# Counting the scores that reach the sixteenth: one burst on VectorE against four comparisons there and sums on GpSimd

## What was changed

The count is taken apart. VectorE still compares a unit's candidates with the bounds, but two tiles at a time, in four instructions of 128x256 that stand between the maxima of the next unit's quarters 4 to 7; for the last unit all four follow its bounds. GpSimd multiplies the last candidate of each piece by 17 and adds the 128 marks of each tile in halves, seven additions, where VectorE had a sum, a maximum and a weighted addition. VectorE waits for GpSimd's sums one unit later, and at the end of the attention. Apart from this, 14 products without a use are put on TensorE at the start, while the weights of the modulation are awaited; they read a constant that VectorE sets first.

```diff
@@ -238,7 +240,7 @@
 
     def load_constants():
         s, other = semaphores()
-        loaded, cond_loaded, silu_done, mod_ready, biased, ident_cast, cleared = [s.take() for _ in range(7)]
+        loaded, cond_loaded, silu_done, mod_ready, biased, ident_cast, cleared, mean_set = [s.take() for _ in range(8)]
         with nc.Block() as block:
             @block.sync
             def _(sp):
@@ -260,7 +262,7 @@
             @block.vector
             def _(dve):
 
-                dve.memset(mean_w[:, :], 1.0 / D)
+                dve.memset(mean_w[:, :], 1.0 / D).then_inc(mean_set, 1)
                 dve.memset(words(k_room[96:128, :]), TWO_ONES)
                 dve.memset(values[:, :, :], 1.0)
                 dve.memset(ones16[:, :], 1.0)
@@ -291,6 +293,10 @@
 
             @block.tensor
             def _(pe):
+                pe.wait_ge(mean_set, 1)
+                halves = mean_w[:, :].bitcast(BF16)[:, 0:P]
+                for _ in range(14):
+                    pe.matmul(ps[:, 7, :], halves, halves.unsqueeze(1).to_broadcast([P, 4, P]), start=True, stop=True)
                 pe.wait_ge(cond_loaded, 48)
                 pe.wait_ge(silu_done, 1)
                 for c in range(M.n):
@@ -1237,7 +1243,7 @@
         neg_loaded = s.take(2)
         (st_ready, below_done, lowered, exp_done, dve_weighed, pv_done, a_ready, max_done, small, bounded, counted, neg_ready,
          neg_turned, rows_ready, o_copied, o_turned, inverted, normalised, all_turned, most_done,
-         most_turned, picked, picks_copied) = [s.take() for _ in range(23)]
+         halved, summed, most_turned, picked, picks_copied) = [s.take() for _ in range(25)]
         units = PAIR * GROUPS
         tiles = CTX_TILES
         steps = units * tiles
@@ -1246,6 +1252,7 @@
         all_quarters = units * quarters
         pieces = 4
         few = 8 * pieces * len(QUARTERS)
+        levels = int(math.log2(few)) - 1
         lead = quarters + 13
         first_quarter = [min(all_quarters, lead + round(quarters * h / (2 * tiles))) for h in range(turns + 1)]
         tail = 2 * min(n for n in range(steps + 1) if first_quarter[2 * n] == all_quarters)
@@ -1256,7 +1263,7 @@
         reached = ctx_flat[:, 17 * few:25 * few].rearrange("p (r c) -> p r c", r=8)
         counts = normed[:, 0:8 * units]
         most = normed[:, 8 * units:9 * units]
-        full = normed[:, 9 * units:9 * units + 8]
+        seventeen = normed[:, N - few:N]
         top = normed[:, 128:128 + 2 * 8 * TOPK].rearrange("p (u r k) -> p u r k", u=2, r=8)
         lowest = max8[:, 0:8]
         below = [part(4 * GROUP * TOK + 256 * i, [256]).bitcast(BF16) for i in range(3)]
@@ -1421,6 +1428,27 @@
                 mm.then_inc(all_turned, 1)
                 idle_products(pe, 8, 1)
 
+            @block.gpsimd
+            def _(pool):
+                def halve(width, u):
+                    half = width // 2
+                    return pool.tensor_tensor(reached[:, :, 0:half], reached[:, :, 0:half], reached[:, :, half:width], ALU.add)
+
+                eighths = seventeen.rearrange("p (r c) -> p r c", r=8)
+                pool.memset(seventeen, float(TOPK + 1)).then_inc(halved, 1)
+                pool.wait_ge(halved, 1)
+                for u in range(units):
+                    k = 1 + (levels + 1) * u
+                    pool.wait_ge(counted, 4 * (u + 1))
+                    last = reached[:, :, 7::8]
+                    pool.tensor_tensor(last, last, eighths, ALU.mult).then_inc(halved, 1)
+                    for level in range(levels):
+                        pool.wait_ge(halved, k + 1 + level)
+                        halve(few >> level, u).then_inc(halved, 1)
+                    pool.wait_ge(halved, k + 1 + levels)
+                    pool.tensor_tensor(counts[:, 8 * u:8 * u + 8], reached[:, :, 0], reached[:, :, 1], ALU.add) \
+                        .then_inc(summed, 1)
+
             @block.vector
             def _(dve):
                 def choose(n):
@@ -1435,9 +1463,14 @@
                     m.then_inc(max_done, 1)
                     if quarter < 3 and n >= 4:
                         bound(n // 4 - 1, quarter)
+                    if u >= 1 and 4 <= c < 8:
+                        dve.wait_ge(bounded, 24 * u)
+                        count_reached(u - 1, slice(2 * c - 8, 2 * c - 6))
                     if n == all_quarters - 1:
                         for k in range(3):
                             bound(n // 4, k)
+                        for k in range(4):
+                            count_reached(u, slice(2 * k, 2 * k + 2))
 
                 def bound(i, k):
 
@@ -1454,7 +1487,6 @@
                         dve.max(best_[:, 8:16], rest).then_inc(bounded, 1)
                         if r == 7:
                             split_bounds(u)
-                            count_reached(u)
 
                 def split_bounds(u):
 
@@ -1476,19 +1508,14 @@
                     dve.wait_ge(small, k + 4)
                     dve.tensor_tensor(parts[:, :, 2, :], left, parts[:, :, 1, :], ALU.subtract).then_inc(neg_ready, 1)
 
-                def count_reached(u):
-
-
-                    k, of = 4 * u, counts[:, 8 * u:8 * u + 8]
+                def count_reached(u, tiles_):
+
+
                     if u >= 1:
-                        dve.wait_ge(counted, k)
-                    bound_ = top[:, u % 2, :, TOPK - 1:TOPK].to_broadcast([P, 8, few])
-                    dve.tensor_tensor(reached, candidates[:, u % 2, :, :], bound_, ALU.is_ge).then_inc(counted, 1)
-                    dve.wait_ge(counted, k + 1)
-                    dve.tensor_reduce(of, reached, AX.X, ALU.add).then_inc(counted, 1)
-                    dve.tensor_reduce(full, reached[:, :, 7::8], AX.X, ALU.max).then_inc(counted, 1)
-                    dve.wait_ge(counted, k + 3)
-                    dve.scalar_tensor_tensor(of, full, float(TOPK), of, ALU.mult, ALU.add).then_inc(counted, 1)
+                        dve.wait_ge(summed, u)
+                    bound_ = top[:, u % 2, tiles_, TOPK - 1:TOPK].to_broadcast([P, 2, few])
+                    dve.tensor_tensor(reached[:, tiles_, :], candidates[:, u % 2, tiles_, :], bound_, ALU.is_ge) \
+                        .then_inc(counted, 1)
 
                 def heads_to_tokens(u):
 
@@ -1520,7 +1547,7 @@
                     if h >= tail:
                         weigh(h)
 
-                dve.wait_ge(counted, 4 * units)
+                dve.wait_ge(summed, units)
                 dve.tensor_reduce(most, counts.rearrange("p (u t) -> p u t", u=units), AX.X, ALU.max).then_inc(most_done, 1)
                 dve.wait_ge(most_turned, 1)
                 turned = ps[0:1, 0:2, :].rearrange("p a (u t) -> p (a u) t", u=4)
```

More of the change, by code:

```diff
@@ L16 @@
+import math
 import numpy as np
```

## The computation

```python
scores = jnp.einsum('bqhd,bkhd->bhqk', q, k) / jnp.sqrt(jnp.float32(D)).astype(h.dtype)
top_s, top_i = jax.lax.top_k(scores, TOPK)          # TOPK = 16 of 1601
attn = jax.nn.softmax(top_s, axis=-1)
v_bh = jnp.transpose(v, (0, 2, 1, 3))
vg = jnp.take_along_axis(v_bh[:, :, None, :, :], top_i[..., None], axis=3)
o = jnp.einsum('bhqk,bhqkd->bqhd', attn, vg).reshape(B, L, C)
```

## The kernel as it stood

| | before |
|---|---|
| time, median of 3 runs | 2259.61 us (2255.3 to 2265.97) |
| the profiled execution's own time | 2261.73 us |
| its span in the profile | 2260.0 us |
| mean granted clock of TensorE | 0.958 |

### Profiler output for the unedited kernel

The page is one execution under the profiler, slowest core; times in us unless marked ns, Lnnn a source line. Parts: engine busy times, 40 slices in busy tenths (PEclk is TensorE's granted clock), DMA queues, the critical chain, the costliest instruction groups (busy, mean ns, idle before and its releaser), DMA issues. The chain is left out here.

```text
span 2260.0 us, 40811 instructions
## 1 busy us (share of the span) xinstructions
PE 2037.9 (90%) x15182; PEld 940.6 (42%) x15182; DVE 1528.7 (68%) x4691; ACT 1309.3 (58%) x2642; POOL 137.4 (6%) x131
## 2 busy tenths in 40 slices
PE   8988999889999888889789899998899998989887
PEld 5543443443444433333345434444434444333333
DVE  4376873658872479999634767837587634899995
ACT  1344776355766527778424447763467655288874
POOL 1012000030000200000000120001300002000000
PEclk9999999999999899989899999999999998998989
DMA  4003110103200120110010032101132001201100
GB/s 195 0 12 67 34 35 2 41 18 56 48 15 3 27 34 18 23 29 18 3 71 0 12 67 40 29 1 41 26 59 47 5 4 26 34 18 34 23 13 7
DMA packets 16496, 69.72 MB, mean 31 GB/s; under 512 B 6128, under 2 KB 7408, under 8 KB 12656
## 3 DMA queue, kind: packets, MB, share of 16 engines
q1 hardware_dynamic: 16272, 66.83, 13.6%
HBM read 17.90 MB, written 0.52 MB: 8 GB/s over the span
## 5 line engine op out<-in xcount | busy, mean ns | idle before, releaser
L1056 DVE TENSOR_REDUCE maxima<-ps 128x1 f32<-128x801 f32 (+3 forms) x656 | 579.8, 920 | 137.7 <-PE ps L893 96.7
L1191 ACT ACTIVATE shared<-ps 128x512 f32<-128x512 f32 (+1 forms) x960 | 522.3, 597 | 207.6 <-PE ps L940 205.8
L1434 DVE MAX8 ctx<-ps 128x8 f32<-128x100 f32 (+1 forms) x2048 | 382.8, 257 | 26.6 <-PE ps L1314 25.8
L1562 ACT ACTIVATE shared<-ps 128x512 f32<-128x512 f32 (+1 forms) x416 | 247.8, 602 | 66.8 <-PE ps L1350 50.0
L313 PE MATMUL ps<-ident 128*128 128x512 bf16 x978 | 266.8, 390 | 9.4 <-issue 8.7
L959 PE MATMUL ps<-shared,values 128*32 128x256 f32 (+1 forms) x3328 | 269.1, 396 | 0.0
L940 PE MATMUL ps<-q_stack,k_room 99*128 99x256 bf16 (+1 forms) x1504 | 237.1, 279 | 4.1 <-ACT shared L1191 1.3
L1549 ACT ACTIVATE shared<-ps 128x512 bf16<-128x512 f32 (+1 forms) x344 | 206.2, 600 | 34.5 <-PE ps L1341 34.5
L1314 PE MATMUL ps<-k_room,q_stack 96*128 96x400 bf16 (+1 forms) x512 | 167.1, 351 | 52.5 <-DVE ctx L1434 51.9
L893 PE MATMUL ps<-k_room,q_stack 96*128 96x512 bf16 (+2 forms) x768 | 189.5, 335 | 7.9 <-DVE maxima L1056 2.7
L940 PEld LDWEIGHTS ps<-q_stack,k_room 99*128 99x128 bf16 (+1 forms) x1504 | 110.9, 99 | 181.3 <-ACT shared L1191 114.7
(11 more groups left out here) (261 smaller groups left out, 2487.6 us busy)
## 6 DMA issues: line engine op xcount, KB each, us to landing
k_room<-k_room SPq DMA_DIRECT2D x80, 300.2 KB
k_room<-k_parts SPq DMA_DIRECT2D x120, 100.1 KB
weights<-in_weights SPq DMA_DIRECT2D x1, 5187.0 KB, 17.5
shared<-shared SPq DMA_DIRECT2D x16, 300.2 KB
shared<-in_tokens SPq DMA_DIRECT2D x2, 1677.0 KB, 11.2
ctx<-in_ctx SPq DMA_DIRECT2D x2, 1601.0 KB, 6.8
shared<-in_rope SPq DMA_DIRECT2D x2, 1601.0 KB, 6.7
q_stack<-neg_rows SPq DMA_DIRECT2D x192, 3.0 KB
```

The lines of the kernel that those rows point to most:

```text
L1056: dve.tensor_reduce(dst, src, AX.X, ALU.max).then_inc(max_done, 1)
L1191: e = act.activation(probs[n % 4][0:rows, 2 * hp:2 * hp + 2, :], src, ACT.Exp, scale=SCALE)
L1434: m = dve.max(candidates[:, u % 2, r, at:at + 8], ps[:, n % 3, k:QUARTERS[quarter][1]:pieces])
L1562: act.activation(probs[n % 4][0:rows, 2 * hp:2 * hp + 2, :], src, ACT.Exp, scale=SCALE) \
```

## On the chip

Run time went down by 2.6%.

| | before | after |
|---|---|---|
| time, median | 2259.11 us (2255.3 to 2265.97) | 2201.68 us (2196.57 to 2204.46) |
| ratio to before, 95% interval | | 0.974 (0.9723 to 0.9757) |
| the profiled execution's own time | 2261.73 us | 2196.57 us |
| its span in the profile | 2260.0 us | 2194.9 us |
| mean granted clock of TensorE | 0.958 | 0.977 |

What follows compares the result with a forecast made beforehand. VectorE was taken to bound the top-16 attention, TensorE and ScalarE close behind. 20 us there plus 2 us at the start made about 22 us: 2238 us, range 2224 to 2252.

Steps and rivals of the forecast that it cites:

- VectorE is the fullest engine there, and what it sheds counts nearly whole: In the top-16 attention's maxima: VectorE busy 44.3 of 46 us in the lead, 30.4 of 33 us steady; saves 1.4 us a unit.
- 20 of 22 were counted: Top-16 attention: 22 us shed by VectorE over sixteen units, about 0.9 of it counted because TensorE and ScalarE are close behind.
- Cutting the burst spares the product queue a stall: Top-16 attention: pieces should also spare the product queue a stall; no gain added, about 0.9 of the sum counted.
- The 0.90 in the steady stretch: TensorE's granted clock in the attention's steady stretch, given with its busy time of 28.9 of 33 us.
- The clock is a risk: Both steady stretches, roughly 500 us: denser products lower the clock from 0.90 to about 0.86, ending near 2272 us; slower 0.05.
- GpSimd's sums are hidden: Top-16 attention: sums have some 33 us until needed, the last unit's hide behind the weighing; nothing added.
- The idle products at the start give 2 us: Modulation at the start: idle products ahead may quicken its 58 small products; bounded to 3.4 us, counted as 2 us.

## Looking back

### Why the time fell by more than twice what was predicted

**The main cause.** The change removed two things of about equal size: 25 us of work from the engine that sets the pace, and about 27 us that TensorE's halved clock had cost. The prediction had the first and missed the second. With the old count left whole on VectorE, and products without a use filling the time in which TensorE stood still, the kernel took 2233.03 us, 27 us less than before (ratio 0.9891, 0.9865 to 0.9917): that is the price of the clock, measured by itself. The interval leaves 19 to 31 us for it, and the windows of the profiled executions below give 31, twice 15.6.

**How the old count cost clock.** The timeline of TensorE before the change, at one count (start us, us, operation; in brackets the idle time before it and what ended it):

```profile
876.23 0.38 PE L1341 MATMUL ps<-q_stack,k_room 99*128 99x256 bf16 x2
880.08 0.51 PE L1314 MATMUL ps<-k_room,q_stack 96*128 96x400 bf16 x1 [3.47 <-DVE ctx L1434]
...
882.29 0.61 PE L1341 MATMUL ps<-q_stack,k_room 99*128 99x256 bf16 x2
...
886.61 0.38 PE L1341 MATMUL ps<-q_stack,k_room 99*65 99x256 bf16 x2
```

Windows of the same stretch (us, busy PE, PEld, DVE, ACT, POOL, granted clock, DMA share, GB/s):

```profile
876.00:879.40 3.40, 0.61 (x4) 0.20 (x2) 3.26 (x8) 1.51 (x3) 0.00 (x0) 0.95 0.01 2
879.40:882.80 3.40, 2.72 (x14) 0.89 (x15) 3.30 (x20) 0.73 (x2) 0.00 (x0) 0.50 0.00 0
882.80:886.20 3.40, 3.40 (x18) 1.18 (x17) 1.75 (x9) 2.28 (x4) 0.00 (x0) 0.55 0.01 2
886.20:890.40 4.20, 4.20 (x36) 1.83 (x33) 3.98 (x24) 4.15 (x9) 0.00 (x0) 1.00 0.07 24
```

The scores go round three PSUM banks, so while VectorE counted instead of emptying them TensorE had nothing to do for 3.47 us. Then its granted clock was 0.50, the 1.2 GHz level, nearly to 886.20, and a pair of products took 0.61 us instead of 0.38. Now VectorE waited for TensorE: it was busy only 1.75 of 3.40 us. Every steady unit repeated this; their stalls in the first pair were 3.47 to 3.63 us. After the change TensorE's longest stall in the steady units is 0.94 us and the clock holds 1.00:

```profile
867.58 0.34 PE L1321 MATMUL ps<-k_room,q_stack 96*128 96x400 bf16 x1 [0.84 <-DVE ctx L1462]
...
868.90 0.39 PE L1348 MATMUL ps<-q_stack,k_room 99*128 99x256 bf16 x2
```

The Trainium skill, "TensorE: Matmul & The Clock Gate", section "HAM oscillation — how this bites in real kernels", describes this for a loop that waits for DMA: each wait lets the clock fall, and every turn starts slow. This trace agrees, with VectorE as what is waited for.

**The sum over a pair's maxima.** The windows from the first MAX8 to the start of the last, before and then after:

```profile
814.20:1072.90 258.70, 228.52 (x1599) 94.83 (x1599) 244.34 (x1351) 187.31 (x369) 0.00 (x0) 0.92 0.13 24
```

```profile
807.70:1040.00 232.30, 214.69 (x1576) 90.24 (x1604) 230.82 (x1351) 186.36 (x369) 27.72 (x56) 1.00 0.14 27
```

The stretch is 26.4 us shorter: VectorE is busy 13.5 us less and idle 12.9 us less (14.4 to 1.5). With the old count left whole and the stall filled it was 243.10 us, so 15.6 of the 26.4 came back with the clock and 10.8 with the work. Two pairs make 53 of the 57 us. Each pair's last count stands outside the window: from turning the last bounds to the next scores TensorE took 3.48 us (1075.24 to 1078.72), and now 1.94 (1042.33 to 1044.27), another 1.5 us a pair.

**Point by point.**

- *VectorE is the fullest engine there, and what it sheds counts nearly whole.* Right. Four comparisons hold it 1.3 us where the old count held it 2.88; the maxima shrank by 10.8 us a pair for that, 21.6 for both, and the last counts give 3 more: 25 us, where 20 of 22 were counted.
- *Cutting the burst spares the product queue a stall, but TensorE and ScalarE are close behind, so nothing is added for the stall and a tenth of the gain is taken off.* This is the step that failed: the stall was put at nothing, and with its clock it was worth about 27 us. The 0.90 in the steady stretch was read as a fixed clock under load, while it was the mean of 1.00 and one fall to 0.50 in each unit, caused by the burst itself. So TensorE was not an independent limit close behind: without the stall its busy time in a pair's maxima fell from 228.5 to 214.7 us.
- *The clock is a risk, since denser products might lower it from 0.90 to 0.86 and end near 2272 us.* The wrong way round: denser products kept it at 1.00. The sum was off too: 500 us at 0.86 in place of 0.90 are 23 us more, which makes 2261 us of the forecast 2238 and not 2272.
- *GpSimd's sums are hidden.* Right. They took 3.96 us in a unit of 29.60, and VectorE is never seen to wait for them.
- *The idle products at the start give 2 us.* The profiled execution of the changed kernel got nothing from them; two other kernels with the same start got the 2 us. The timelines of the start, before and then after:

```profile
8.48 12.51 PE L304 MATMUL ps<-shared 128*128 128x4 f32 x58 [8.48 <-ACT shared L290]
...
21.02 0.28 DVE L285 TENSOR_TENSOR mod_all<-ps,biases 128x116 f32<-128x116 f32 x1 [3.43 <-PE ps L304]
```

```profile
1.13 5.22 PE L299 MATMUL ps<-mean_w 128*128 128x512 bf16 x14 [1.13 <-DVE mean_w L265]
...
8.52 12.37 PE L310 MATMUL ps<-shared 128*128 128x4 f32 x58 [2.17 <-ACT shared L292]
...
20.93 0.28 DVE L287 TENSOR_TENSOR mod_all<-ps,biases 128x116 f32<-128x116 f32 x1 [3.32 <-PE ps L310]
```

The idle products ended at 6.35 us, TensorE stood still for 2.17 us, and the 58 products ran at a clock of 0.50 and 0.51. The modulation was ready 0.09 us earlier. In the kernel with the count spread but left on VectorE the same start went faster:

```profile
8.61 10.36 PE L310 MATMUL ps<-shared 128*128 128x4 f32 x58 [2.81 <-ACT shared L292]
...
19.01 0.28 DVE L287 TENSOR_TENSOR mod_all<-ps,biases 128x116 f32<-128x116 f32 x1 [1.40 <-PE ps L310]
```

Here the modulation was ready 2.01 us earlier than before, and in the kernel with the sums on GpSimd and the comparisons in one burst 1.98 us (at 19.04). Windows of the first 2 us of the 58 products, before, after, and with the count spread on VectorE, for which the next 2 us follow:

```profile
8.40:10.40 2.00, 1.92 (x10) 1.95 (x10) 2.00 (x1) 0.00 (x0) 0.45 (x1) 1.00 0.77 332
```

```profile
8.40:10.40 2.00, 1.88 (x10) 1.91 (x10) 2.00 (x1) 0.00 (x0) 0.44 (x1) 0.57 0.77 332
```

```profile
8.40:10.40 2.00, 1.79 (x17) 1.82 (x17) 2.00 (x1) 0.07 (x1) 0.45 (x1) 1.00 0.86 373
10.40:12.40 2.00, 2.00 (x14) 2.00 (x14) 1.04 (x2) 0.00 (x0) 0.00 (x0) 0.64 1.15 498
```

Where the clock was still up when the products began, 17 of them ran in 2 us, and 10 where it had fallen. The row of before prints 1.00 beside the slow pace of 10, so the 1.00 that the rows of before print for the start can't be the clock that these products had. So the term of 2 us was sound in size, and in these three executions it came or stayed away with the moment at which the clock fell.

**What was needed.** Spreading alone, with all of the count left on VectorE, took 2230.66 us, and sending the sums away alone, with the four comparisons in one burst, 2222.79 us; both have the idle products at the start. In the second TensorE still stood still for 2.0 to 2.1 us in every steady unit, and the clock fell each time. Both together take 2201.68 us.

**What stays open.** Maxima and last counts make 53 + 3 = 56 us of the profiled executions' 65. The other 9 lie outside: the first maxima began 6.5 us earlier (807.7 against 814.2), in stages that the change does not touch. The granted clock there differs too, 0.88 before and 0.93 after between 700 and 800 us, which fits; but these are single executions, and what moves the clock in those stages was not isolated. The medians differ by 57 us, so little of the 9 is left in them. By the medians the step from the old count with its stall filled (2233.03 us) to the changed kernel (2201.68 us) is 31 us, where the windows give 25 and the start up to 2; the rest is not explained. How often the idle products at the start bring their 2 us is not known: three executions show them, two with the gain.

### What to carry to other kernels

A granted clock between 0.50 and 1.00 over a long stretch was a mean here: look at short windows around each stall of TensorE before taking it for a limit. The price of a burst on another engine is its length and then the slowed products behind it. Cut such a burst into pieces that the buffers between the engines can hide; where it can't be cut, products without a use in the gap bought back the clock here (27 us). Moving work to an idle engine and spreading what remains are two separate gains, and either alone gave up 21 to 29 us of the 57.

### What the runs showed of the hardware

With the sums on GpSimd and the comparisons in one burst, a stall of 2.01 to 2.10 us lowered the clock to half in each of the six steady units of a pair; in the changed kernel stalls of up to 0.94 us did so in none. The prediction had not thought of stalls this short. But the length of a stall does not settle it. In the first of these two kernels a stall of 2.25 us ahead of the steady units left the clock at 1.00, in both pairs; the products of 512 columns behind it took 0.81 us for three, as before it (timeline of TensorE, then windows of the stall and of what follows):

```profile
838.35 0.81 PE L319 MATMUL ps<-ident 128*128 128x512 bf16 x3
841.41 0.34 PE L1321 MATMUL ps<-k_room,q_stack 96*128 96x400 bf16 x1 [2.25 <-DVE ctx L1462]
841.60 0.81 PE L319 MATMUL ps<-ident 128*128 128x512 bf16 x3
```

```profile
839.00:841.40 2.40, 0.17 (x1) 0.00 (x0) 2.37 (x11) 0.00 (x0) 0.52 (x1) 1.00 0.00 0
841.40:845.00 3.60, 3.58 (x18) 1.60 (x19) 3.60 (x23) 0.26 (x1) 3.19 (x6) 1.00 0.00 1
```

What sets the two apart was not tested. Nor does a busy row of TensorE keep the clock up: the 58 products at the start fill it for 12.37 us without a break at a granted clock of 0.50, and where they began at 1.00 the clock fell while they filled the row (0.64 over a window in which TensorE was busy 2.00 of 2.00 us). So a busy TensorE in the profile is no sign of a fast one. GpSimd's sums beside VectorE's maxima slowed these by nothing that shows: MAX8 took 249 ns on average with them, and 253 with the same spread count and no GpSimd. The Trainium skill, "SBUF — State Buffer", section "SBUF: two separate sides", says that the two engines share a pair of ports that one operation holds alone; the maxima here read PSUM. MATCH_REPLACE8, whose rows name two tiles in SBUF, took 269 to 279 ns in all its 128 runs, some of them beside the sums (such as that at 873.73 us). So no run here shows such a wait, and none put the sums against a long VectorE operation with two inputs in SBUF.
